# A fused decoder layer on eight cores: TensorE subtracts the row maximum in place of GpSimd, the feed-forward rounding is placed anew, and the instruction orders are planned anew

## The chip, the cores and the metric

The kernel is written in Bass for one Trainium2 chip and runs on all 8 of its cores. Each core computes 4 of the 32 sequences by itself; the cores don't exchange data. The metric is the device time in microseconds (us) of the slowest core; several executions are given by their median. Beside it stands one execution taken by the hardware profiler, whose span runs from the first to the last instruction of its slowest core.

## What is computed

The reference is one post-norm decoder layer for x and ctx, both 32 x 128 x 128 float32 (sequence, token, channel). Cut to what matters:

```python
x = layernorm(x + mixer(x))          # RMS norm, 4-tap causal convolution, SiLU, projections, rotary values,
                                     # chunked decaying cumulative sum, head mix, gate, projection, + x
# cross attention, 16 heads of 8 channels
scores = Q @ K.T / sqrt(8)           # per head 128 x 128
keep the 32 largest of each row, all others -inf
A = softmax(scores); x = layernorm(x + (A @ V) @ Wo + bo)
# feed-forward, 128 -> 512 -> 128, every input rounded:
def fixed_quant(x, 8, frac): return clip(round(x * 2**frac), -128, 127) / 2**frac
h = fixed_quant(x, 8, 4) @ fixed_quant(w1, 8, 6).T + b1q
h = relu(fixed_quant(h, 8, 4))
x = layernorm(x + h @ fixed_quant(w2, 8, 6).T + b2q)
```

## The kernel before, in words

**Tiling.** A core holds its 4 sequences with the 128 tokens (or 128 channels) on the partitions. The mixer works in three groups: sequence 0, sequence 1, sequences 2 and 3 (`MIXER_GROUPS`). The attention works in 32 *units* (`UNITS`): a unit is a pair of heads of one sequence, so its scores are 128 x 256, and sequence b has the units 8b to 8b+7. The output part (attention projection, norm, feed-forward, norm) works in three groups f: sequences 0 and 1 (f = 0), sequence 2 (f = 1), sequence 3 (f = 2, `LAST`). The DMAs load everything at the start on SyncE's queue and one on ScalarE's; three stores of the output stand at the end.

**A unit u of the attention.** TensorE computes the scores (`scores`), ScalarE copies them to one of 8 slots of `sc_sb` (`scores_copy`, L1271). VectorE finds the 32 largest of each row in 4 rounds of two MAX8 and two MATCH_REPLACE8 (`top_round`, L843 and L863; ORDER's `top.n` is round n, unit n // 4); the last round of a unit has MAX8 alone. Then comes the mask: GpSimd subtracts the 32nd largest (`gaps`, L774), TensorE transposes that (`turn_gaps`), ScalarE takes its sign and the square of the sign (`signs`), TensorE turns these into a rank by two matmuls (`rank`), ScalarE makes a bar of it that is zero for the 32 kept ones and large for the others (`barred`, L1313). Beside it GpSimd subtracts the row's maximum (`falls`, L784), TensorE adds that, transposed, to a bank of zeros (`weigh`), then adds minus the bar (`bar_rest`), ScalarE takes the exponential and so copies the probabilities to `prT` (`exps`), and TensorE multiplies by V (`times_v`), which also gives the row sum by a column of ones. For the last two units (30 and 31) no ones column is there: ScalarE makes the row sums from the 32 largest (`sum_of_top`, L1291, with an accumulator), and V is already multiplied by Wo. Unit 31 is treated by itself: ScalarE computes the exponentials of all scores (`last_exps`, L1319); after the last round VectorE masks them (`probs_last`, L998), takes the reciprocal of the row sums (L1001), multiplies (L1005), TensorE transposes each head (`probs_turn`), ScalarE copies both (`exps.31`, `exps.32`, L1047), TensorE multiplies (`times_v.31`, `.32`), and with that the attention output of group 2 is complete.

**The output part of a group f.** Row moments of the attention's output, reciprocal root, x2 (the normalised rows), then rounding: clip to [-8, 127/16] (`clip_x2`, into q1), times 16 plus 1.5 * 2^23 (`x2_round`, into q2), transpose by TensorE (`xq_turn`), subtract the large number (`xqT_copy`), bias into the bank (`hidden_bias`), four matmuls (`hidden`), ScalarE adds the large number (`h_round`), GpSimd clips above (`clip_hidden`, L748), ScalarE subtracts and takes the relu (`relu`, L1407), matmuls (`ffn_out`), moments, norm, store. For f = 2 VectorE does the element work instead (L966, L974, L976, L984, L987), and ScalarE only the roots and copies.

**What sets the order.** Every engine runs its instructions in the order of its queue. The queues are all cut from one hand-over list `ORDER` of some 820 steps: each engine walks it and issues the steps that it has a function for. A planner made the list outside the kernel; it also holds fillers for TensorE, which compute nothing that is used: `warm.n` (start and end), `idle.n` and `pad.n` (between), each with its own number of 128x256 bf16 matmuls in `WARM`, `IDLE` and `PAD`. Semaphores alone hold an instruction back beyond that. In the tail ORDER has for TensorE: times_v.29, xq_turn.1, turn_gaps.30, hidden_bias.1, on_turn.2, rank.30, weigh.30, attn_out.2, bar_rest.30, ffn_residual.1, hidden.1, times_v.30, probs_turn.31, probs_turn.32, times_v.31, times_v.32; and for ScalarE: x2.1, barred.29, x2_round.1, exps.29, sum_of_top.30, ctx_copy.3, inverse.3, signs.30, last_exps.31, oT_copy.2, xqT_copy.1, barred.30, sum_of_top.31, exps.30, h_round.1, exps.31, exps.32. At the start the GpSimd queue has setup_idents, setup (L656 to L660), setup_keys (L640, L641), setup_marks (L679 to L684), rope_sum.0, vin.0, gate_cap.0.

## Time and profile before

| | |
|---|---|
| median of 3 runs | 137.29 us (137.18 to 140.33) |
| the profiled execution | 137.35 us |
| its span, slowest core (core 5) | 135.6 us |
| spans of the 8 cores | 134.0 to 135.6 us |
| outside the span | 1.75 us |
| busy in the span | PE 88%, weight loads 69%, DVE 86%, ACT 81%, POOL 65% |
| granted TensorE clock, mean | 0.985 on core 5 |

PE is TensorE, PEld its weight loads, DVE VectorE, ACT ScalarE, POOL GpSimd. A number like L843 is the line of the code that issued an instruction. A float32 matmul appears in the records as two (two passes), a transpose of float32 as one. Times of instructions overlap their successors by a fixed part of their latency, so the pace of an engine is read from the starts.

### The profile page before, as it was taken

Reading aid. Unit: us, or ns where it says so; the run is one execution under the profiler, and the core shown is the slowest. Engines: PE = TensorE matmul, PEld = TensorE weight load, DVE = VectorE, ACT = ScalarE, POOL = GpSimd, SP = SyncE. Lnnn points to the kernel's source line nnn. Section 1 sums busy time; section 2 is a strip of 40 time slices with the busy share of each in tenths; the row PEclk is TensorE's granted clock in tenths of the full one; section 3 lists DMA queues with packets and bytes.
Section 4 is the critical chain, followed back from the end, with each engine's and each line's share of the span. In section 5 each row is a group of like instructions: output and inputs, shape, how many; then the busy total and the mean of one; then the engine's idle time right before and its main releaser. Section 6 shows DMA issues by size and latency. Waiting matters only on the chain.

```text
span 135.6 us, 3339 instructions; the slowest of 8 cores (134.0 to 135.6 us)
## 1 busy us (share of the span) xinstructions
PE 119.6 (88%) x847; PEld 93.2 (69%) x847; DVE 117.2 (86%) x696; ACT 110.3 (81%) x361; POOL 87.9 (65%) x180
## 2 busy tenths in 40 slices
PE   5799989989867999999689998899999888898990
PEld 3577667768654967887477876777768767767770
DVE  5439498998999999999999999999999999993342
ACT  4268988998779689888998489979898999998651
POOL 7987357897799397997896348723848584450410
PEclk9999999999999999999998699999999999999998
DMA  3892000000000000000000000000000000010001
GB/s 70 166 265 85 2 5 5 0 0 0 0 2 5 0 0 0 2 0 7 0 0 0 5 2 2 2 0 0 5 2 0 0 5 0 2 39 2 5 0 39
DMA packets 3069, 2.46 MB, mean 18 GB/s; under 512 B 229, under 2 KB 2794, under 8 KB 3050
## 3 DMA queue, kind: packets, MB, share of 16 engines
q1 hardware_dynamic: 2906, 2.18, 6.5%
q8 instruction: 7, 0.11, 0.3%
q14 instruction: 12, 0.10, 0.3%
q10 hardware_dynamic: 144, 0.07, 0.2%
HBM read 1.99 MB, written 0.26 MB: 17 GB/s over the span
## 4 chain that ended last, share of the span: by engine, by line
PE 40%; ACT 24%; POOL 15%; DVE 9%; issue 9%; ACTq 0%; POOLq 0%
PE ps_probsT L1464 12%; PE ps_rank L1464 6%; PE ps_scores L1464 6%; PE ps_ctx L1464 5%; DVE top L843 4%; DVE rest L863 3%; ACT qT L1047 3%; PE ps_rank L1702 3%; ACT barredT L1313 3%; PE ps_e L1464 3%; PE ps_d L1464 3%; ACT prT L1330 2%; POOL fall L784 2%; ACT signT L1304 2%; POOL convdiag L656 2%
## 5 line engine op out<-in xcount | busy, mean ns | idle before, releaser
L843 DVE MAX8 top<-rest 128x8 f32<-128x128 f32 x192 | 45.9, 282 | 0.0
L863 DVE MATCH_REPLACE8 rest<-top,rest 128x128 f32<-128x128 f32 x130 | 35.0, 278 | 0.0
L784 POOL TENSOR_TENSOR fall<-sc_sb,top 128x256 f32<-128x256 f32 x31 | 19.5, 631 | 8.6 <-PE ps_probsT L1464 7.2
L774 POOL TENSOR_TENSOR gap<-sc_sb,top 128x256 f32<-128x256 f32 x31 | 19.1, 616 | 5.2 <-DVE top L843 2.7
L1464 PE MATMUL ps_scores<-kmaskT,qT 128*128 128x256 f32 x62 | 20.1, 407 | 0.1
L1464 PE MATMUL ps_probsT<-ident_sb,fall 128*128 128x128 f32 x124 | 19.5, 281 | 0.0
L1313 ACT ACTIVATE barredT<-ps_rank,cst 128x256 bf16<-128x256 f32 x31 | 14.7, 474 | 3.9 <-PE ps_rank L1464 3.0
L1464 PEld LDWEIGHTS ps_probsT<-ident_sb,fall 128*128 128x128 f32 x124 | 16.9, 198 | 0.9 <-issue 0.5
L863 DVE MATCH_REPLACE8 rest<-top,sc_sb 128x128 f32<-128x128 f32 x64 | 17.2, 277 | 0.0
L1464 PEld LDWEIGHTS ps_ctx<-vaug,prT 128*128 128x128 f32 x120 | 15.4, 191 | 0.6 <-ACT prT L1330 0.2
L843 DVE MAX8 top<-sc_sb 128x8 f32<-128x128 f32 x64 | 15.1, 278 | 0.7 <-ACT sc_sb L1047 0.7
L1464 PE MATMUL ps_ctx<-vaug,prT 128*128 128x9 f32 x120 | 15.0, 244 | 0.0
L1464 PE MATMUL ps_probsT<-half,zeros 128*128 128x256 bf16 x56 | 12.4, 276 | 2.9 <-ACT prT L1330 2.1
L1330 ACT ACTIVATE prT<-ps_probsT 128x256 f32<-128x256 f32 x31 | 11.8, 380 | 3.7 <-PE ps_probsT L1464 3.5
L1306 ACT ACTIVATE nonzeroT<-signT 128x256 bf16<-128x256 bf16 x31 | 12.9, 417 | 1.0
L1702 PE MATMUL ps_rank<-ident_sb,gap 128*128 128x128 f32 x62 | 12.5, 284 | 1.3 <-ACT barredT L1313 1.2
L1047 ACT ACTIVATE sc_sb<-ps_scores 128x256 f32<-128x256 f32 x31 | 11.7, 377 | 1.6 <-PE ps_scores L1464 1.6
L1304 ACT ACTIVATE signT<-ps_rank 128x256 bf16<-128x256 f32 x31 | 11.9, 384 | 0.7 <-PE ps_rank L1702 0.7
L1464 PEld LDWEIGHTS ps_probsT<-half,zeros 128*128 128x128 bf16 x56 | 5.8, 105 | 7.4 <-issue 4.0
L1464 PEld LDWEIGHTS ps_scores<-kmaskT,qT 128*128 128x128 f32 x62 | 9.6, 195 | 1.4 <-issue 1.0
L863 DVE MATCH_VALUE_LOAD rest<-top,rest 128x8 f32 x130 | 10.3, 79 | 0.0
L1702 PEld LDWEIGHTS ps_rank<-ident_sb,gap 128*128 128x128 f32 x62 | 7.2, 145 | 3.8 <-issue 2.8
(334 smaller groups left out, 282.4 us busy)
## 6 DMA issues: line engine op xcount, KB each, us to landing
w_sb<-in_w SPq DMA_DIRECT2D x2, 256.0 KB
wts<-in_weights SPq DMA_DIRECT2D x2, 192.0 KB, 5.2
win_sb<-in_in_proj_w SPq DMA_DIRECT2D x1, 256.0 KB, 5.5
cst<-in_late SPq DMA_DIRECT2D x1, 204.5 KB, 5.5
x_sb<-in_x SPq DMA_DIRECT2D x1, 192.0 KB, 6.8
ctx_sb<-in_ctx SPq DMA_DIRECT2D x1, 192.0 KB, 7.1
out<-out_sb SPq DMA_DIRECT2D x1, 128.0 KB, 1.9
out<-out_sb SPq DMA_DIRECT2D x2, 64.0 KB, 1.6
```

The lines of the kernel that those rows point to most:

```text
L656: st.done(g_.tensor_scalar(convdiag[:, j, :], ident, convw[:, j:j + 1], None, ALU.mult))
L774: g_.tensor_tensor(gap[:, u % MARKS, :, :], sc_sb[:, s, :, :], top[:, s, :, TOPK - 1:TOPK].broadcast_to([P, HG, S]), ALU.subtract)\
L784: g_.tensor_tensor(fall[:, u % MARKS, :, :], sc_sb[:, s, :, :], top[:, s, :, 0:1].broadcast_to([P, HG, S]), ALU.subtract)\
L843: ins = v.max(top[:, s, j, 8 * r:8 * r + 8], left(j))
L863: ins = v.match_replace(rest[:, u % RESTS, j, :], top[:, s, j, 8 * r:8 * r + 8], left(j), TAKEN)
L1047: return a.activation(out_, in_, ACT.Identity, bias=bias, scale=scale)
L1304: a.activation(signT[:, n, :], ps_rank[:, GAP_AT], ACT.Sign).then_inc(q["signs_made"], 1)
L1306: a.activation(nonzeroT[:, n, :], signT[:, n, :], ACT.Square).then_inc(q["nonzero_made"], 1)
L1313: a.activation(barredT[:, u % MARKS, :], ps_rank[:, RANK_AT], ACT.Relu, bias=rank_from)\
L1330: ins = a.activation(out_, in_, ACT.Exp, scale=SCALE)
L1464: return t.matmul(out_, lhsT, rhs, start=start, stop=stop)
L1702: ins = t.transpose(ps_rank[:, token(j)], gap[:, u % MARKS, j, :], ident)
```

## The change

- `falls` goes from GpSimd, with its tile `fall` and its semaphore. `weigh` now transposes the scores themselves (`sc_sb`) into the bank and adds, for each head, one more matmul: the row maximum spread over 128 columns against `minus`, a negated identity.
- The feed-forward rounding is written with fewer steps: x2 is made 16 times as large at once (a constant in the root), so one instruction rounds and clips above, on GpSimd for f = 0 and 1 and on VectorE for f = 2; the bound below is a relu at -128 in `xqT_copy`, and the missing 128 is added to the hidden bank by matmuls with a tile `lowest` of -128. The hidden values of f = 0 are relued by ScalarE, clipped and rounded by GpSimd in two steps (`clip_hidden`, `round_hidden`); those of f = 1 and 2 are done by VectorE.
- For unit 31 the masking instruction gives the row sum by its accumulator output; `sum_of_top.31` goes. The last of the two probability copies is on VectorE (`last_copy`).
- A slot of `sc_sb` is free for a new `scores_copy` once `bar_rest` of the old unit is done, no longer once `falls` is.
- ORDER, WARM, IDLE and PAD are new. The setups of GpSimd come in the order setup_idents, setup_keys, setup_marks (with one instruction more for `minus`), setup, rope_sum.0, setup_mix.0, vin.0, gate_cap.0.

```diff
-WARM = (8, 1, 2, 2, 3, 6, 7, 5, 3, 2, 3, 18, 3, 9,)
-IDLE = (9, 12, 5, 2, 6, 1, 3, 4, 1, 3, 3, 2, 5,)
-PAD = (9, 4, 2, 2, 2, 6,)
+WARM = (8, 1, 1, 2, 12, 4, 7, 4, 3, 11, 5, 9,)
+IDLE = (5, 2, 6, 2, 1,)
+PAD = (6,)
...
+    xs.0 setup_idents.0 squares.0 rms.0 setup_keys.0 warm.0 x_turn.0 setup_marks.0 warm.1 xs_turn.0 xn.0 warm.2
+    ctx_turn.0 conv.0 ctxT_copy.0 warm.3 project_kv.0 wqc.0 setup.0 conv_exp.0 wqc_copy.0 conv_cap.0 warm.4
+    project_dt.0 xT_copy.0 conv_sigmoid.0 k_copy_low.0 silu.0 dt_exp.0 project_values.0 kw.0 dt_cap.0 rope.0 bias.0
...
+    top.121 bar_rest.28 out_rstd.0 turn_gaps.29 times_v.27 top.122 exps.28 out_offset.0 signs.29 neg_max.30
+    weigh.29 top.123 out.0 top.124 rank.29 times_v.28 x2.1 neg_max.31 barred.29 gaps.30 top.125 last_exps.31
+    idle.3 bar_rest.29 turn_gaps.30 clip_x2.1 exps.29 top.126 signs.30 idle.4 times_v.29 hidden_bias.1 top.127
+    ctx_copy.3 weigh.30 inverse.3 sum_of_top.30 normalise.3 probs.31 on_turn.2 xq_turn.1 rank.30 oT_copy.2
+    xqT_copy.1 attn_out.2 barred.30 bar_rest.30 exps.30 ffn_residual.1 hidden.1 exps.31 times_v.30 clip_hidden.1
+    probs_turn.31 probs_turn.32 exps.32 warm.8 times_v.31 times_v.32 ffn_out.1 hidden_bias.2 attn_sum.2 out_sum.1
+    warm.9 xq_turn.2 attn_rstd.2 out_mean.1 out_spread.1 x2.2 out_rstd.1 clip_x2.2 out_offset.1 xqT_copy.2 out.1
+    warm.10 hidden.2 ffn_residual.2 clip_hidden.2 warm.11 ffn_out.2 out_sum.2 out_rstd.2 out.2
...
@@ GpSimd @@
+                st.done(g_.tensor_scalar(minus[:, :], ident, -1.0, None, ALU.mult))
...
-                g_.tensor_scalar(q1[:, w, :], x2[:, w, :], 127.0 / 16, -8.0, ALU.min, ALU.max)\
-                    .then_inc(o[f].sem("q1_ready"), 1)
+                g_.tensor_scalar(q2[:, w, :], x2[:, w, :], MAGIC, MAGIC + 127.0, ALU.add, ALU.min)\
+                    .then_inc(o[f].sem("q2_ready"), 1)
...
-                    g_.tensor_scalar(hu[part_], hr[part_], MAGIC + 127.0, None, ALU.min)\
+                    g_.tensor_scalar(hu[part_], hr[part_], 127.0, MAGIC, ALU.min, ALU.add)\
...
+                    g_.tensor_scalar(hq[part_], hu[part_], -MAGIC, None, ALU.add).then_inc(o[f].sem("hq_ready"), 1)
...
-            def falls(u):
-
-                s = u % SLOTS
-                g_.wait_ge(q["top8_ready"], u + 1)
-
-                wait(g_, q["probsT_ready"], u - MARKS + 1)
-                g_.tensor_tensor(fall[:, u % MARKS, :, :], sc_sb[:, s, :, :],
-                                 top[:, s, :, 0:1].broadcast_to([P, HG, S]), ALU.subtract)\
-                    .then_inc(q["falls_made"], 1)
@@ VectorE @@
-                st.done(v.tensor_scalar(q1[:, w, :], x2[:, w, :], 127.0 / 16, -8.0, ALU.min, ALU.max))
-                st.wait()
-                v.tensor_scalar(q2[:, w, :], q1[:, w, :], 16.0, MAGIC, ALU.mult, ALU.add)\
+                v.tensor_scalar(q2[:, w, :], x2[:, w, :], MAGIC, MAGIC + 127.0, ALU.add, ALU.min)\
...
                     st.done(v.scalar_tensor_tensor(masked[:, j, :], rest[:, u % RESTS, j, :], TAKEN,
-                                                   ex[:, j, :], ALU.is_le, ALU.mult))
-                v.wait_ge(q["sums_ready"], UNITS - FOLDED)
+                                                   ex[:, j, :], ALU.is_le, ALU.mult,
+                                                   accum_out=sums[:, u - FOLDED, j:j + 1]))
+                st.wait()
...
+            def last_copy(p):
+
+                u, heads = piece(p)
+                v.wait_ge(q["probsT_ready"], p + 1)
+                v.wait_ge(q["pv_done"], u - RING + 1)
+                v.tensor_copy(prT[:, u % RING, heads[0], :], wide(probsT_bank(p), heads))\
+                    .then_inc(q["last_copied"], 1)
...
+                elif step == "clip_hidden" and n > 0:
+                    quantise_hidden(n)
...
+                elif step == "exps" and n == PIECES - 1:
+                    last_copy(n)
@@ ScalarE @@
-                wait(a, q["falls_made"], u - SLOTS + 1)
+                wait(a, q["probsT_ready"], u - SLOTS + 1)
...
-            def x2_round(f):
...
-                copy(xqT[:, cols(which)], wide(HEADS_BANK[f], which), bias=minus_magic[:, :])\
+                a.activation(xqT[:, cols(which)], wide(HEADS_BANK[f], which), ACT.Relu, bias=minus_lowest[:, :])\
...
-            def relu(f):
...
@@ TensorE @@
-                t.wait_ge(q["falls_made"], u + 1)
+                s = u % SLOTS
+                t.wait_ge(q["top8_ready"], u + 1)
...
                 for j in range(HG):
-                    mm(ps_probsT[:, token(j)], fall[:, u % MARKS, j, :], ident, start=False, stop=False)
+                    mm(ps_probsT[:, token(j)], sc_sb[:, s, j, :], ident, start=False, stop=False)
+                    mm(ps_probsT[:, token(j)], top[:, s, j, 0:1].broadcast_to([P, P]), minus[:, :],
+                       start=False, stop=False)
...
+                    for c in range(per):
+                        mm(b[:, n_tok * c:n_tok * (c + 1)].rearrange("p (b s) -> p b s", s=S), w1T[:, per * n + c, :],
+                           lowest[:, :].unsqueeze(1).broadcast_to([P, len(OUTPUT_GROUPS[f]), S]),
+                           start=False, stop=False)
```

## Rows read from the trace of the kernel before

**Rows 1.** Windows of the whole span: stretch, length, busy per engine, clock, DMA

```profile
0.00:17.40 17.40, 14.57 (x81) 10.49 (x81) 9.54 (x29) 10.81 (x41) 12.55 (x50) 1.00 0.47 115
17.40:122.00 104.60, 95.37 (x685) 75.01 (x684) 103.17 (x653) 91.78 (x294) 73.10 (x127) 0.98 0.01 3
122.00:135.60 13.60, 9.67 (x82) 7.67 (x82) 4.50 (x15) 7.68 (x28) 2.26 (x4) 0.97 0.04 11
```

**Rows 2.** Timeline of VectorE: start, duration, instruction, idle before and releaser

```profile
21.10 0.49 DVE L843 MAX8 top<-sc_sb 128x8 f32<-128x128 f32 x2 [0.46 <-ACT sc_sb L1047]
...
24.22 0.47 DVE L843 MAX8 top<-sc_sb 128x8 f32<-128x128 f32 x2
...
31.51 0.17 DVE L930 TENSOR_TENSOR_SCAN carr<-fade,seeds 128x4 f32<-128x4 f32 x1 [0.68 <-POOL seeds L566]
```

**Rows 3.** Windows of three stretches, to compare VectorE with GpSimd busy and not

```profile
38.00:44.00 6.00, 3.98 (x26) 2.66 (x24) 6.00 (x40) 5.16 (x17) 5.75 (x7) 1.00 0.01 4
86.00:92.00 6.00, 5.52 (x46) 4.40 (x44) 6.00 (x40) 4.86 (x18) 2.21 (x5) 1.00 0.01 1
74.00:80.00 6.00, 6.00 (x40) 5.21 (x39) 6.00 (x39) 3.68 (x11) 2.75 (x6) 0.76 0.01 3
```

**Rows 4.** Timeline of TensorE inside a unit: the pace of its instructions

```profile
109.91 0.27 PE L1464 MATMUL ps_probsT<-half,zeros 128*128 128x256 bf16 x1
110.02 0.61 PE L1464 MATMUL ps_probsT<-ident_sb,fall 128*128 128x128 f32 x4
110.46 0.60 PE L1464 MATMUL ps_scores<-kmaskT,qT 128*128 128x256 f32 x2
```

**Rows 5.** Groups of TensorE's instructions, 17.4 to 122 us: busy, mean ns, idle before

```profile
L1464 PE MATMUL ps_probsT<-ident_sb,fall 128*128 128x128 f32 x120 | 18.9, 281 | 0.0
...
L1464 PE MATMUL ps_probsT<-half,zeros 128*128 128x256 bf16 x55 | 12.1, 277 | 2.9 <-ACT prT L1330 2.1 <-POOL fall L784 0.5
...
L1464 PE MATMUL ps_ctx<-half 128*128 128x256 bf16 x56 | 8.2, 272 | 0.0
```

**Rows 6.** Groups of GpSimd's instructions: count, busy, mean ns, idle before, releasers

```profile
L784 POOL TENSOR_TENSOR fall<-sc_sb,top 128x256 f32<-128x256 f32 x31 | 19.5, 631 | 8.6 <-PE ps_probsT L1464 7.2 <-DVE top L843 1.2
...
L748 POOL TENSOR_SCALAR hu<-hr 128x512 f32<-128x512 f32 x3 | 4.4, 1489 | 4.8 <-ACT hr L1047 4.8
```

**Rows 7.** Timeline of the start: GpSimd's setup, ScalarE's key copy, VectorE's scan

```profile
9.54 0.54 POOL L680 TENSOR_SCALAR bar<-ident_sb 128x128 bf16<-128x128 f32 x1
...
9.15 0.81 ACT L1047 ACTIVATE kmaskT<-ps_ctx,bkmask,vec 128x128 f32<-128x128 f32 x2 [0.35 <-POOL bkmask L641]
...
12.71 0.42 DVE L930 TENSOR_TENSOR_SCAN fin<-shrink,vin 128x128 f32<-128x128 f32 x1
```

**Rows 8.** Timeline of the end: GpSimd, ScalarE, VectorE

```profile
120.00 0.63 POOL L774 TENSOR_TENSOR gap<-sc_sb,top 128x256 f32<-128x256 f32 x1
...
122.56 0.68 ACT L1319 ACTIVATE ex<-sc_sb,negmax 128x128 f32<-128x128 f32 x2
...
124.63 0.39 ACT L1330 ACTIVATE prT<-ps_probsT 128x256 f32<-128x256 f32 x1
...
123.35 0.49 DVE L998 SCALAR_TENSOR_TENSOR masked<-rest,ex 128x128 f32<-128x128 f32 x2 [1.43 <-ACT ex L1319]
124.75 0.17 DVE L1001 RECIPROCAL last_rden<-sums 128x2 f32<-128x2 f32 x1 [0.90 <-ACT top_exps L1291]
124.95 0.48 DVE L1005 TENSOR_SCALAR pr<-masked,last_rden 128x128 f32<-128x128 f32 x2
127.03 0.30 DVE L954 BATCH_NORM_STATS2 bst<-ps_e 128x6 f32<-128x128 f32 x1 [1.60 <-PE ps_e L1464]
...
128.84 0.23 DVE L976 TENSOR_SCALAR q<-q 128x128 f32<-128x128 f32 x1
130.38 0.69 DVE L984 TENSOR_SCALAR hu<-ps_scores 128x512 f32<-128x512 f32 x1 [1.31 <-PE ps_scores L1464]
131.11 0.43 DVE L987 TENSOR_SCALAR hq<-hu 128x512 bf16<-128x512 f32 x1
```

233 lines of the change are left out of this document (114 added, 119 removed).

## The prediction

> **What bounds the kernel now.** The first view to read is the windows over the whole span, cut at the first and the last round of the top-32 search. It has three stretches [rows 1]. In the middle one, 104.6 us of 135.6, VectorE is busy 103.2 us, so nothing that another engine saves there moves the end unless it removes one of VectorE's 1.4 us of waits. TensorE has 95.4 us busy there, but its times overlap. ScalarE has 91.8 and GpSimd 73.1. The second view is VectorE's own timeline [rows 2]. One unit to the next takes 24.22 - 21.10 = 3.12 us, and 32 such units are 100 us; the scans of the mixer take the rest. Its waits in the loop are 0.46 us for the first copied scores and 0.68 us for `seeds`, plus some 0.2 us that the windows leave. The last view is the timeline of the end [rows 8]: after the rounds stop at 121.92 us VectorE waits 1.43 us for ScalarE's exponentials of unit 31 and 0.90 us for its row sums. So the span is a serial start of 17.4 us, a VectorE-bound middle and a serial end of 13.7 us.
>
> **The change part by part.**
>
> *GpSimd's subtraction goes.* It is 31 instructions of 0.631 us, 19.5 us of GpSimd's 73.1 [rows 1, 6]. GpSimd doesn't bound, so this is worth 0 by itself; what can come of it is a shorter `seeds` wait. In the new list, however, the scan that waits is again one round behind the state scan, and GpSimd still has `gaps.3` and `dt_cap.2` ahead of `seed.1`. The bounds are 0 and -1.14 us (both named waits gone) [rows 2]; the first needs scores that come by the same chain as before, so I take -0.4, half and a bit of the `seeds` wait. Upwards the bound belongs to TensorE, below.
>
> Whether GpSimd slows VectorE is visible in two stretches. With GpSimd busy 5.75 of 6 us VectorE does 40 instructions, and with 2.21 of 6 us it does 40 as well [rows 3]. So I take 0 for contention. The Trainium skill (SBUF — State Buffer, Terms) says that the two share a port pair held for a full instruction, so that "the loser fully blocks"; taken alone it would promise a faster VectorE loop once 19.5 us of GpSimd work go. By that rule, the trace disagrees for MAX8 and MATCH_REPLACE8.
>
> *TensorE's added matmuls.* Four more float32 records a unit. Four records of 128 columns take 110.46 - 110.02 = 0.44 us, one bf16 filler 0.11 us [rows 4]. 31 units x 0.44 = 13.6 us are added; the matmuls with -128 add four of 256 columns for f = 0 and four of 128 for f = 1, 0.7 us. Fillers in the middle go from 56 + 25 = 81 to 16 + 6 = 22 (IDLE and PAD; the other 30 of the 55 zero matmuls [rows 5] are `weigh`'s own), which gives 59 x 0.11 = 6.5 us back. Now the capacity: 685 records [rows 1] at 0.11 are 75 us, and the float32 records of 256 columns, 2 for the scores of each of 31 units [rows 4] and a dozen of the mixer, take twice that, 8 more: 83 of 104.6 us. After: 83 + 14.3 - 6.5 = 91 us. TensorE stays below VectorE, with 14 us free instead of 22. The scores run units ahead of VectorE (8 slots), which covers late instructions; the new release of a slot comes some 5 us after the old one would, 1.5 of the 7 units, and is hidden too. If the cover is gone, every late score is a VectorE wait. I take 0; the bounds are 0 and +7.8 us, the whole net addition.
>
> *Start.* GpSimd now does `setup_keys` ahead of `setup`. Today ScalarE waits 0.35 us for it, and its two key copies from 9.15 to 9.96 stand in front of `dt_exp` [rows 7]: freed by at most 0.35, by 0.1 as I take it, since the projection ends about then. Against it: `minus` costs 0.54 us (as `bar` does) and `setup_mix.0` about as much, both now ahead of `vin.0`, which the scan at 12.71 needs [rows 7]; `squares.2` is now ahead of `gate_sigmoid.0` and `ctxT_copy.1` ahead of `mixer_rstd.0` on ScalarE. GpSimd's 1.1 us lie mostly in the slack that it has while VectorE works from the capped step to that scan; without that slack they would all be on the path. I let 0.2 of it all through. Together +0.1, bounds -0.35 and +1.1.
>
> *End.* Unit 31 first. `last_exps.31` moves ahead of `signs.30`, so VectorE masks at 121.95 and not 123.35; the row sum comes from the masking instruction, so the 0.90 us wait goes. Its probabilities, ended at 125.43, could end 1.4 + 0.9 = 2.3 us earlier [rows 8], near 123.2. The accumulator output is not shown on VectorE before; its bounds are 0 and, by the shortest VectorE instruction there, twice the reciprocal's 0.17 us [rows 8], and it is hidden by what follows. The Trainium skill (VectorE: DVE Perf Modes, Two Vector instructions with no wait between them) says that such an operation is two instructions, the main one and an accumulator read; by it the 2.3 would be some 0.2 to 0.3 less.
>
> What is late next is unit 30: its probabilities are copied at 124.63, and in TensorE's queue the transposes of unit 31 stand behind `bar_rest.30`, `hidden.1` and `times_v.30`. Its chain starts with `gaps.30`, which GpSimd began at 120.00 though VectorE had unit 30's rounds done at 118.2 (121.92 less the 3.12 of a unit and the two replacements that only the last unit has, 0.5): it stood behind x2's rounding, and now goes ahead of it. That gives up to 1.3 us. Then `signs.30` no longer waits for `sum_of_top.30`, but `rank.30` stands behind `on_turn.2`, and so behind `normalise.3`, and `barred.30` behind two copies. I take 0.8 us, so unit 30's copy is at 123.8. Then comes a new piece on VectorE: the hidden values of f = 1, 0.69 + 0.43 = 1.1 us by the f = 2 rows, in front of the last copy. `hidden.1` ends near 124.4, VectorE is free at 125.5, the copy (0.3 by half of ScalarE's 256 columns in 0.39 and its fixed part) ends at 125.8. The last matmuls follow, about 0.6 as four such records last [rows 4], and the moments start at 126.4 in place of 127.03, a gain of 0.65. Bounds: 0 (the order of unit 30 gives nothing and the 1.1 us eat the rest) and 2.2.
>
> Then the rounding of x2 for f = 2 is one instruction in place of two, -0.25 us on the path [rows 8]. The matmuls with -128 for f = 2 lie in front of the fillers, which are cut from 18 to 11, and cost 0; without that cover 0.2. `round_hidden.0` costs GpSimd two instructions of up to 1.49 us [rows 6] at round 105 of 128; what they feed is needed only by `out_sum.0` five rounds later and by no unit: 0.
>
> **The sum.** +0.1 (start) - 0.4 (waits in the loop) + 0 (TensorE) - 0.65 (unit 31 and 30) - 0.25 (rounding) = -1.2 us. The profiled execution took 137.35 us (135.6 and 1.75 around it), so 136.15; it lies 0.06 above the median of the runs, so the forecast is 136.1 us.
>
> **The rivals.**
>
> *A, the end runs straight.* If the planner's order lets unit 30 finish as early as VectorE's probabilities, the end gains 2.2 + 0.25, and with both waits of the loop gone 1.0 more: 137.3 - 3.4 = 133.9 us. For it: each wait removed is on the path in the rows. Against it: three engines must all be free at the right tenth, and 1.1 us of new work stand on VectorE itself.
>
> *B, TensorE takes over the bound (slower).* Net 7.8 us on an engine that must keep its order. Its granted clock had a mean of 0.76 in one stretch of 6 us (between the levels 2.4 and 1.2 GHz) in which it was busy throughout [rows 3]; that costs it (1 - 0.76) x 6 = 1.4 us, today hidden behind VectorE. In the stretches where the mixer's last group and the feed-forward run beside the units, scores could come late. From 1.2 us of waits for scores on, the change loses. With half of the 7.8 us showing: 137.3 - 1.2 + 3.9 = 140.0; in a milder form 138 to 139. Against it: 14 us are free on the average and the scores run ahead.
>
> *C, nothing of the end arrives.* Unit 30 is no earlier and VectorE's new piece sits on the path: only 0.25 and part of the loop's waits, 136.9 us. For it: ScalarE's queue between 118 and 125 us is full.
>
> *D, the shared port.* VectorE's loop gets faster with GpSimd's 19.5 us gone. One per cent of 104.6 us would be 1.0 us, so 135.0 us. The same count in both stretches [rows 3] leaves it next to no chance. This is the rule of the Trainium skill's SBUF page weighed above, taken at its word.
>
> **How the numbers follow.** Forecast 0.50, A 0.17, B 0.12, C 0.19, D 0.02. The forecast's own range is 135.3 to 136.8. For eight in ten I reach down into A and up over C and the mild half of B: 134.0 to 138.2. Two per cent of 137.3 is 2.75 us, about what a measurement of this kernel can tell from no change; the lines are 134.55 and 140.05. Faster by more: most of A and a little of the forecast's lower edge, 0.16. Slower by more: the hard half of B, 0.05. Between them 0.79.
>
> **What would show each step.** Right: the windows show a middle of 103.5 to 104.6 us with VectorE's waits at or below 1.4; TensorE has about 124 more records of `ps_probsT` and 59 fewer fillers; the mask of unit 31 starts within 0.1 us of the last round; the moments start 4.3 to 4.7 us after that round (5.1 now); one rounding instruction ahead of `xq_turn.2`. Wrong: VectorE waits for `sc_sb` more than twice (B); the moments come under 3.6 us after the last round (A) or at 5 (C); the first round starts later than 17.9 us or before 17.1; MAX8 below 0.275 us on the mean (D).

## The result and the profile after

The changed kernel takes 139.07 us (median of 4, 138.97 to 139.88), 1.016 times the kernel before, 95% interval 1.011 to 1.021: slower and clear of noise, though whether by 2% is not settled. The forecast was 136.1 us, with a range of 134.0 to 138.2: the change was to gain, it lost, and the time lies above the range. In some executions of every version the cores of one die run at a lower clock and the time is longer; ratios are taken from the others alone, medians from all. The profiled execution took 138.97 us; its slowest core, core 3, has a span of 137.2 us.

The windows of core 3 after, cut like [rows 1] (columns as there):

```profile
0.00:18.60 18.60, 15.52 (x86) 11.89 (x87) 9.72 (x30) 10.75 (x41) 13.09 (x49) 1.00 0.42 107
18.60:122.65 104.05, 98.75 (x744) 81.94 (x742) 102.72 (x653) 89.50 (x285) 59.35 (x99) 1.00 0.01 3
122.65:137.20 14.55, 10.93 (x95) 8.55 (x94) 5.59 (x20) 6.43 (x26) 0.77 (x3) 0.99 0.03 10
```

The middle is 0.55 us shorter, start and end are 1.2 and 0.95 us longer. In the middle VectorE is busy all but 1.3 us (1.4 before). TensorE has 59 records more (124 for the maximum came, 59 fillers went; some records are missing from each trace) and is busy 98.8 of 104.0 us. In the profile's chain that ended last, TensorE's `ps_probsT` was 12% and TensorE 40% in all; now:

```profile
PE 66%; ACT 18%; issue 6%; DMA 4%; DVE 3%; SPq 1%; POOL 1%; ACTq 0%
PE ps_probsT L1458 23%; PE ps_scores L1458 9%; PE ps_ctx L1458 7%; PE ps_rank L1458 7%; PE ps_d L1458 6%; PE ps_rank L1696 4%; DMA wts<-in_weights 4%; PE ps_e L1458 3%; PE ps_b L1458 3%; ACT barredT L1322 3%; ACT qT L1062 2%; ACT kmaskT L1062 2%; ACT signT L1313 1%; ACT prT L1341 1%; PE ps_c L1458 1%
```

Yet VectorE hardly waits for TensorE in the loop. VectorE's waits between 18.6 and 122.65 us are one line (0.7 + 0.7 us on core 5 before):

```profile
DVE top L846 <- ACT sc_sb L1062: 1.3, 3, 0.5
```

So the loss isn't there. The timelines of the end, of VectorE and then of GpSimd, TensorE and ScalarE, answer to [rows 8]:

```profile
119.03 0.47 DVE L846 MAX8 top<-sc_sb 128x8 f32<-128x128 f32 x2
...
122.65 0.28 DVE L999 SCALAR_TENSOR_TENSOR masked<-rest,ex 128x128 f32<-128x128 f32 x1
122.86 0.08 DVE L999 DVE_READ_ACCUMULATOR masked<-rest,ex 128x1 f32 x1
...
123.39 0.48 DVE L1007 TENSOR_SCALAR pr<-masked,last_rden 128x128 f32<-128x128 f32 x2
127.01 0.69 DVE L985 TENSOR_SCALAR hu<-ps_b 128x512 f32<-128x512 f32 x1 [3.14 <-PE ps_b L1458]
...
128.07 0.28 DVE L1015 COPY prT<-ps_scores 128x128 f32<-128x128 f32 x1
128.94 0.30 DVE L957 BATCH_NORM_STATS2 bst<-ps_e 128x6 f32<-128x128 f32 x1 [0.58 <-PE ps_e L1458]
...
130.50 0.23 DVE L977 TENSOR_SCALAR q<-x 128x128 f32<-128x128 f32 x1
...
134.86 0.41 DVE L969 TENSOR_SCALAR out_sb<-ps_d,mv,rs 128x128 f32<-128x128 f32 x1 [0.60 <-ACT rs L1095]
...
119.79 0.62 POOL L789 TENSOR_TENSOR gap<-sc_sb,top 128x256 f32<-128x256 f32 x1
...
123.48 0.27 PE L1458 MATMUL ps_probsT<-half,zeros 128*128 128x256 bf16 x1
...
124.70 0.27 PE L1458 MATMUL ps_rank<-signT,by_sign 128*128 128x256 bf16 x1
...
126.57 0.40 PE L1458 MATMUL ps_b<-xqT,w1T 128*128 128x128 bf16 x4
...
127.31 0.27 PE L1745 MATMUL ps_probsT<-ident_sb,pr 128*128 128x128 f32 x1
...
126.30 0.39 ACT L1341 ACTIVATE prT<-ps_probsT 128x256 f32<-128x256 f32 x1 [0.52 <-PE ps_probsT L1458]
```

Both waits of VectorE on unit 31 are gone, and its probabilities are done 1.6 us earlier than in [rows 8]. Then it waits 3.14 us: TensorE works through unit 30 (`zeros` at 123.48, rank at 124.70), and what VectorE needs next stands behind that. Unit 30's copy to `prT` is at 126.30, where it was at 124.63.

**Two measures.** Profile rows give two figures that make runs comparable. The *tail* is from the start of unit 31's first MAX8 to the start of the moments (L957): here 128.94 - 119.03 = 9.91 us, and 125.41 - 118.18 = 7.23 us on core 6 before. The *lag* of unit u is the start of ScalarE's copy of its probabilities to `prT` minus the start of VectorE's first MAX8 on unit u+1: how far the mask chain is behind the search, for unit 30 after 126.30 - 119.03 = 7.3 us. Core 6 before, VectorE and then ScalarE:

```profile
118.18 0.48 DVE L843 MAX8 top<-sc_sb 128x8 f32<-128x128 f32 x2
...
121.80 0.50 DVE L998 SCALAR_TENSOR_TENSOR masked<-rest,ex 128x128 f32<-128x128 f32 x2
...
125.41 0.30 DVE L954 BATCH_NORM_STATS2 bst<-ps_e 128x6 f32<-128x128 f32 x1 [1.59 <-PE ps_e L1464]
...
123.02 0.38 ACT L1330 ACTIVATE prT<-ps_probsT 128x256 f32<-128x256 f32 x1
```

In us:

| | unit 0 | 6 | 12 | 18 | 23 | 24 | 29 | 30 | tail |
|---|---|---|---|---|---|---|---|---|---|
| before, core 5 (slowest) | 7.2 | 12.7 | 10.9 | 8.0 | 7.5 | 8.9 | 5.0 | 6.4 | 8.8 |
| before, core 4 (core 6 for the tail) | 7.2 | 12.7 | 10.9 | 6.4 | 6.0 | 7.4 | 3.4 | 4.9 | 7.23 |
| after, core 3 | 6.2 | 8.2 | 8.7 | 8.2 | 8.2 | 9.9 | 6.0 | 7.3 | 9.91 |

This shows two things that the page of the slowest core hides. Before, the chain comes far behind and catches up, from 12.7 to 6.0 us at unit 23; after, it stays at 8 to 9 us from unit 6 to unit 23. What follows changes the lag by about as much in both. And the core whose rows were shown is not the norm: core 5 gained 1.6 us of lag at its clock of 0.76 [rows 3] and kept it to the end. Its wait of 1.43 us for the exponentials came with that lag: on core 6 the masking starts 3.62 us after unit 31's first MAX8, without a wait, and after it is 3.62 us as well (122.65 - 119.03). Against cores 4 and 6 the tail is 2.7 us longer, against core 5 it is 1.1.

### The profile page after: what moved, and what is told of

It is laid out like the page before. It is cut to its first block, busy times and chain, and to the rows that moved or that the text cites. A ratio compares the mean times of both kernels' runs of the same rounds, so it can differ in the third digit from the quotient of the medians.

```text
span 137.2 us, 3419 instructions; the slowest of 8 cores (136.3 to 137.2 us)
## 1 busy us (share of the span) xinstructions
PE 125.2 (91%) x919; PEld 102.4 (75%) x919; DVE 118.0 (86%) x701; ACT 106.7 (78%) x350; POOL 73.2 (53%) x151
## 4 chain that ended last, share of the span: by engine, by line
PE 66%; ACT 18%; issue 6%; DMA 4%; DVE 3%; SPq 1%; POOL 1%; ACTq 0%
PE ps_probsT L1458 23%; PE ps_scores L1458 9%; PE ps_ctx L1458 7%; PE ps_rank L1458 7%; PE ps_d L1458 6%; PE ps_rank L1696 4%; DMA wts<-in_weights 4%; PE ps_e L1458 3%; PE ps_b L1458 3%; ACT barredT L1322 3%; ACT qT L1062 2%; ACT kmaskT L1062 2%; ACT signT L1313 1%; ACT prT L1341 1%; PE ps_c L1458 1%
## 5 line engine op out<-in xcount | busy, mean ns | idle before, releaser
L1458 PE MATMUL ps_probsT<-minus,top 128*128 128x128 f32 x124 | 24.0, 275 | 0.0
L1458 PE MATMUL ps_probsT<-ident_sb,sc_sb 128*128 128x128 f32 x124 | 23.9, 275 | 0.0
L1458 PE MATMUL ps_scores<-kmaskT,qT 128*128 128x256 f32 x62 | 19.4, 395 | 0.8 <-issue 0.5
L1458 PEld LDWEIGHTS ps_probsT<-minus,top 128*128 128x128 f32 x124 | 18.8, 192 | 0.0
L1458 PEld LDWEIGHTS ps_probsT<-ident_sb,sc_sb 128*128 128x128 f32 x124 | 18.6, 190 | 0.1
L1458 PE MATMUL ps_probsT<-barredT,bar 128*128 128x256 bf16 x31 | 8.5, 275 | 1.6 <-ACT barredT L1322 1.3
L1458 PE MATMUL ps_probsT<-half,zeros 128*128 128x256 bf16 x37 | 9.2, 271 | 0.8 <-ACT prT L1341 0.3
```

The costliest lines, as they stand in the source:

```text
L1458: return t.matmul(out_, lhsT, rhs, start=start, stop=stop)
```

## The experiments

Theory 1: TensorE's added load holds the mask chain back, and the lag is paid after the last round. Theory 2: queue positions in the new orders do it. Theory 3: the clock: a TensorE with gaps loses it on single cores. Theories 4 to 6 came later and stand in the expectations of the runs that they were made for. A tail or lag without more is from a core with a mean clock of 0.988 or above. In the cuts of ORDER below only the steps of which the text speaks are left. All ratios are to the kernel before, in runs on the same chip (its medians there: 137.1 to 137.3).

**1. No added matmul.** The row maximum is not subtracted at all: this kernel leaves that work out.

```diff
-                    mm(ps_probsT[:, token(j)], top[:, s, j, 0:1].broadcast_to([P, P]), minus[:, :],
-                       start=False, stop=False)
```

> The kernel after, without the added matmul of the row maximum against the negated identity: the row maximum is not subtracted from the scores (left out), everything else and the order stay. Theory 1 (TensorE's added 0.44 us a unit saturates it, so the mask chain trails VectorE by 6 to 10 us and the trail is paid after the last round): the copy of unit 30's probabilities starts about 5 us or less after unit 31's first round instead of 7.3, the median falls by 2 to 2.6 us, ratio to the kernel before about 1.000. Theory 2 (the new order, with GpSimd's and ScalarE's waits in it, makes the late end whatever TensorE's load): the start of that copy moves by under 0.5 us, ratio stays at 1.012 to 1.018.

139.06 us (137.31 to 140.09, 10 runs), ratio 1.009 (1.004 to 1.014). In the profile, cores 0 and 3 with the full clock have spans of 134.4 and 134.2 us and core 0 a tail of 8.34; core 4 has 136.9 us at a clock of 0.974. Its windows of 100 to 135 us, against those of core 0:

```profile
100.00:122.00 22.00, 19.54 (x146) 15.26 (x145) 22.00 (x144) 18.83 (x67) 10.81 (x19) 0.95 0.03 8
122.00:135.00 13.00, 11.35 (x82) 8.94 (x81) 5.34 (x17) 5.07 (x20) 0.52 (x3) 0.83 0.02 6
```

```profile
100.00:122.00 22.00, 19.33 (x152) 15.12 (x150) 21.97 (x144) 19.14 (x69) 10.65 (x19) 1.00 0.03 8
122.00:135.00 13.00, 8.76 (x76) 6.66 (x73) 5.06 (x15) 4.50 (x17) 0.42 (x2) 1.00 0.04 11
```

Theory 1 holds on the full-clock cores: 2.2 us come back, 1.6 in the tail and 0.6 from the first round to unit 31's. On the slowest core the lower clock takes it again, so the median hardly moves.

**2. Without the fillers between first and last round.**

```diff
-IDLE = (5, 2, 6, 2, 1,)
-PAD = (6,)
+IDLE = (0, 0, 0, 0, 0,)
+PAD = (0,)
```

> The kernel after without the 22 fillers of TensorE in the middle (IDLE and PAD all 0; the warm-up and tail fillers stay). They are 22 x 0.11 = 2.4 us of TensorE's time, 16 of them from round 22 on. Theory 1: -0.3 to -1.5 us, ratio 1.005 to 1.013, unless the granted clock falls in a gap, which would show and cost. Theory 2: no change, ratio 1.016.

140.93 us, ratio 1.026 (1.015 to 1.037). Six cores have spans of 136.2 to 136.7 us, on the mean 0.3 less than the same cores after, with the same lags; cores 0 and 4 have 139.9 at a clock of 0.957. Core 0, 40 to 60 us:

```profile
40.00:60.00 20.00, 18.24 (x106) 15.08 (x106) 16.25 (x102) 14.10 (x43) 11.87 (x18) 0.76 0.01 1
```

VectorE is busy 16.25 of 20 us there. The fillers, 2.4 us of TensorE's time, cost nearly nothing on the other cores: work that lies in a gap is no load. And theory 3 has a case, two cores of eight.

**3. The subtraction back on GpSimd in the new order** (`falls.n` ahead of `bar_rest.n-1`), **and 4. the matmuls for the maximum in the old order** (the opposite edit to the kernel before, ORDER and fillers kept).

```diff
+                g_.tensor_tensor(fall[:, u % MARKS, :, :], sc_sb[:, s, :, :],
+                                 top[:, s, :, 0:1].broadcast_to([P, HG, S]), ALU.subtract)\
+                    .then_inc(q["falls_made"], 1)
...
-                    mm(ps_probsT[:, token(j)], sc_sb[:, s, j, :], ident, start=False, stop=False)
-                    mm(ps_probsT[:, token(j)], top[:, s, j, 0:1].broadcast_to([P, P]), minus[:, :],
-                       start=False, stop=False)
+                    mm(ps_probsT[:, token(j)], fall[:, u % MARKS, j, :], ident, start=False, stop=False)
```

> The kernel after with GpSimd's subtraction of the maximum back (31 instructions, each put in the list ahead of the bar of the unit before), and the added matmuls of the maximum gone; rounding, last row sums and the rest of the order stay. Theory 1: ratio to the kernel before 0.995 to 1.002, as GpSimd has room and TensorE's load is back to that of before less the fillers. Theory 2: ratio 1.012 to 1.02.

> The kernel before with only this part changed: GpSimd's subtraction gone, the scores themselves transposed and the maximum subtracted by the added matmuls; order and fillers of before (81 fillers in the middle stay). Theory 1: TensorE gets 13.6 us more in a stretch where it has some 20 us free by count but a saturated chain from unit 13 on: the trail at the end grows by more than in the kernel after, +3 to +6 us, ratio 1.02 to 1.045. Theory 2: as TensorE's load matters little, ratio 0.995 to 1.005.

149.54 us (1.089, 1.082 to 1.095) and 147.39 us (1.075, 1.069 to 1.081). What TensorE and VectorE waited for between 18 and 124 us, in the first of them (core 2), says why it can't be used for theory 1 (its cores also have clocks of 0.926 to 0.962):

```profile
PE ps_probsT L1470 <- POOL fall L799: 9.9, 8, 3.4
```

```profile
DVE top L858 <- ACT sc_sb L1074: 3.9, 3, 3.2
```

My place for `falls` was bad. The second has its loss in both parts: VectorE is busy 17.96 and 17.72 us of the two 20 us stretches from 40 to 80 us (core 4), the lag of unit 30 is 11.1 us and the tail 13.5.

**5. All of the change but the matmul and the orders** (orders and fillers of before, `falls` on GpSimd), **6. the row sum alone.**

```diff
-                                                   ex[:, j, :], ALU.is_le, ALU.mult))
-                v.wait_ge(q["sums_ready"], UNITS - FOLDED)
+                                                   ex[:, j, :], ALU.is_le, ALU.mult,
+                                                   accum_out=sums[:, u - FOLDED, j:j + 1]))
+                st.wait()
```

> The changed kernel with the subtraction of the row maximum back on GpSimd and with the orders and fillers of the kernel before; what stays of the change is the new rounding, unit 31's row sum by the accumulator, the f = 1 hidden values and the last probability copy on VectorE. Theory 1 (TensorE's 13.6 us of added matmuls keep the mask chain late): nothing of that load is here, so the trail after the last round is that of before or shorter: 0.25 us less by the rounding, up to 0.9 by the row sum, 1.1 more where VectorE's new piece shows; 136.3 to 137.5 us and spans of 133.5 to 135.5. Theory 2 (the new orders make the end late): the same, since the orders are the old ones. Theory 4 (the new VectorE pieces at the end are what costs): over 138 us, with the last copy behind hq in the trace.

> The kernel before with one part of the change: the masking instruction gives unit 31's row sum, ScalarE's sums of the 32 largest of unit 31 go. All theories: VectorE's wait of 0.84 to 0.90 us ahead of the reciprocal goes; unit 30's copy comes at most 0.6 us earlier, as ScalarE has two activations and two accumulator reads less ahead of it. If the end follows unit 30's copy, 0.2 to 0.6 us are gained (136.7 to 137.1), if it follows the probabilities of unit 31, 0.9 (136.4).

The row sum alone: 137.27 us, 1.001 (0.997 to 1.004); the tail is 7.23 us (core 0), as before. VectorE's `pr` is 0.8 us earlier, and its next wait is 2.39 us where it was 1.59:

```profile
122.54 0.48 DVE L1006 TENSOR_SCALAR pr<-masked,last_rden 128x128 f32<-128x128 f32 x2
125.41 0.30 DVE L954 BATCH_NORM_STATS2 bst<-ps_e 128x6 f32<-128x128 f32 x1 [2.39 <-PE ps_e L1465]
```

So VectorE's wait for the row sums was never on the path. The other run surprised: 142.24 us, 1.037 (1.032 to 1.043). Its lag equals that of before to 0.3 us up to unit 23 (6.3 us), and then is 10.5 at unit 24. GpSimd's timeline there, and that of the kernel before (both core 4):

```profile
101.40 3.93 POOL L756 TENSOR_SCALAR hu<-hr 128x512 f32<-128x512 f32 x2
105.40 2.95 POOL L768 TENSOR_SCALAR hq<-hu 128x512 bf16<-128x512 f32 x2
108.32 0.61 POOL L793 TENSOR_TENSOR gap<-sc_sb,top 128x256 f32<-128x256 f32 x1
```

```profile
101.54 2.95 POOL L748 TENSOR_SCALAR hu<-hr 128x512 f32<-128x512 f32 x2
104.45 0.62 POOL L774 TENSOR_TENSOR gap<-sc_sb,top 128x256 f32<-128x256 f32 x1
```

The new rounding of f = 0 holds GpSimd 6.9 us in place of 2.95, and a unit's threshold subtraction (`gap`, at 108.32 in place of 104.45) stands behind it.

**7. The maximum of one head alone (that of the other is left out), 8. unit 29's subtraction ahead of the offset.**

```diff
+                    if j == 0:
...
-    attn_offset.1 barred.28 gaps.29 weigh.28
+    barred.28 gaps.29 attn_offset.1 weigh.28
```

> The changed kernel with the added matmul for the first head of each unit alone: two records of 128 columns less a unit, 6.8 us of TensorE's time in all (the row maximum of the second head is left unsubtracted). Theory 1: on cores with the full clock half of what leaving out all of them gave (2.2 us), so spans of 135.2 to 135.9 and the last units' copies about 1 us nearer to VectorE; the slowest core with its clock decides the time, 138 to 139 us. Theory 2 (orders alone): spans of 136.3 to 137.2 as in the changed kernel. Theory 3 (gaps in TensorE's work cost clock on single cores): one to three cores with a granted clock of 0.97 to 0.99 that are 1 to 2 us longer than the others.

> The changed kernel with one step moved: GpSimd subtracts unit 29's threshold before it makes the offset of the second norm of f = 1, not behind it. In the changed kernel that subtraction stood 1 to 2.7 us behind its data. Theory 2 (queue waits make the late end): unit 29's and 30's copies come 0.5 to 1.5 us earlier and the time falls by as much, 137.6 to 138.6 us. Theory 1 (a saturated TensorE, paid after the last round): the chain is as late as before, 138.8 to 139.3 us, as TensorE has no gap that the earlier subtraction could use.

Half of the matmuls: 137.13 us, 1.001 (0.998 to 1.004), spans of 134.3 to 134.7 us at full clock, tail 8.34 (core 2, VectorE and then ScalarE), lag 5.7 at unit 30: as with none.

```profile
117.95 0.47 DVE L846 MAX8 top<-sc_sb 128x8 f32<-128x128 f32 x2
...
126.29 0.30 DVE L957 BATCH_NORM_STATS2 bst<-ps_e 128x6 f32<-128x128 f32 x1 [0.58 <-PE ps_e L1458]
...
123.64 0.38 ACT L1341 ACTIVATE prT<-ps_probsT 128x256 f32<-128x256 f32 x1 [0.52 <-PE ps_probsT L1458]
```

So the first 6.8 us of load are free and the second cost all, 1.6 us in the tail and 0.5 in the loop, where unit 7's wait for scores goes. The step moved: 138.59 us, 1.013 (1.008 to 1.018). That is at the edge of what theory 2 had forecast, but the tail of 9.86 and the lag of 7.2 at unit 30 (core 1) are those of after; what is gained is an earlier first round, 17.82 us for 18.20 as the mean of the cores, ahead of the step that was moved. This one queue position gives nothing; the orders as a whole are not cleared by it.

**9. Run 5 with f = 0 rounded as before, 10. the maximum as bf16 in the changed kernel.**

```diff
-                    g_.tensor_scalar(hu[part_], hr[part_], 127.0, MAGIC, ALU.min, ALU.add)\
+                    g_.tensor_scalar(hu[part_], hr[part_], MAGIC + 127.0, None, ALU.min)\
...
+                        a.activation(hq[part_], hu[part_], ACT.Relu, bias=minus_magic[:, :])\
...
+                    if u < FOLDED:
+                        high = top[:, s, j, 0:1].bitcast(BF16)[:, 1:2]
+                        mm(ps_probsT[:, token(j)], high.broadcast_to([P, P]), minus16[:, :], start=False, stop=False)
```

> The run with the code of the change, the subtraction on GpSimd and the old orders took 142.2 us. Here the hidden values of f = 0 are rounded as before (ScalarE adds the large number, GpSimd has one minimum, ScalarE the relu). Theory 5 (the two GpSimd passes of f = 0 with two operations in the first, 3.93 + 2.95 us in one block against 2.95, make the subtraction of unit 25's threshold 3.9 us late, and the chain never recovers): the lag of the chain at unit 24 is back at 7 to 7.5 us and the time at 136.5 to 138 us. If something else of the new code is at fault (the later release of a slot, the new VectorE piece of f = 1): 139 us or more.

> The changed kernel, but for units 0 to 29 the row maximum enters its matmul as the upper half of its float32 bits, read as bf16, against a bf16 negated identity: one record of 128 columns a head in place of two. The shift is the same for all of a row and so falls out of the softmax; nothing is left out. Half of the added TensorE load goes, as in the run with the maximum of one head alone. Theory 1: 137.0 to 137.6 us, full-clock cores with spans of 134.3 to 134.8. If the first half went for another reason (the data, or the number of records): 138 us or more.

The first: lag at unit 24 back at 7.7, 138.30 us (1.015, 1.008 to 1.022; its slowest core had a clock of 0.981, the others spans of 134.9 to 135.4). Its tail is 126.09 - 118.26 = 7.83 us (core 4), 0.6 more than before: 0.35 of it in the lag of unit 30 (5.2), 0.25 between that copy and the moments (2.65 us for 2.4), where VectorE's f = 1 piece now is. The second, with all of the computation in it: 137.31 us, 1.002 (0.999 to 1.006), tail 8.35, lag 5.7. It matches run 7 with a different half of the load, so it is the size of the load that counts.

**11. Run 10 with f = 0 as before and run 8's edit, 12. that with half of one group of early fillers.**

```diff
-WARM = (8, 1, 1, 2, 12, 4, 7, 4, 3, 11, 5, 9,)
+WARM = (8, 1, 1, 2, 6, 4, 7, 4, 3, 11, 5, 9,)
```

> As the run with the maximum in bf16, and with unit 29's threshold subtraction ahead of the offset, and the f = 0 hidden values rounded as before (one GpSimd pass of 2.95 us in place of 6.9, two relus of 0.6 us each more on ScalarE). Theory 5: the jump of the lag at unit 24, 1.6 us, goes to under 0.7, and what is left of it at the end falls; 136.3 to 137.0 us. Theory 1 alone (the end of the lag is set by TensorE over the last units, whatever stood in between): as the bf16 run, 136.8 to 137.6.

> As the run before it in this list, with 6 in place of 12 fillers ahead of the projection of dt (WARM[4]). The first round of the top-32 search comes 0.4 to 1.2 us earlier on cores where the fillers ran at 0.21 us each (the projection then waits for the 9.24 us at which its input is ready, not for the fillers' end at 10.24), and nothing else moves: 135.6 to 136.6 us, faster than the kernel before by 0.5 to 1.2 %. If the fillers hold the granted clock, the following stretch has a lower one and the gain is lost.

Both expectations fell: 138.71 us (1.014, 1.010 to 1.018) and 140.51 (1.018, 1.009 to 1.027, from two of its six executions, 138.33 and 140.11). In the new order ScalarE is as full as GpSimd is in the old one. The two relus put 1.32 us into its queue, and the lag at unit 24 is 9.5 where it was 8.4, with unit 30 at 6.7 for 5.7 (core 1):

```profile
103.22 1.32 ACT L1414 ACTIVATE hq<-hu,minus_magic 128x512 bf16<-128x512 f32 x2
```

With 6 fillers the first round came at 17.7 to 18.1 us on six cores and at 20.3 and 20.5 on two (17.7 to 18.6 with 12). That the fewer fillers did it is not shown: run 5, with the fillers of before, has one core at 20.98.

**13. and 14. The f = 1 piece and unit 30's steps moved, in run 10's kernel; 15. run 4 without its fillers.**

```diff
-    times_v.30 clip_hidden.1 probs_turn.31 probs_turn.32 exps.32 times_v.31 times_v.32 ffn_out.1 attn_sum.2
-    x2.2 clip_x2.2 xqT_copy.2 hidden.2 ffn_residual.2
+    times_v.30 probs_turn.31 probs_turn.32 exps.32 times_v.31 times_v.32 attn_sum.2
+    x2.2 clip_x2.2 clip_hidden.1 xqT_copy.2 hidden.2 ffn_out.1 ffn_residual.2
```

> The run with the maximum in bf16 (137.3 us), with one more edit: VectorE's two instructions on the hidden values of f = 1 (1.1 us) stand behind the rounding of x2 of f = 2 in place of ahead of the last probability copy, and what hangs on them on the other engines follows. Theory 6 (that piece stands on the path: its bank comes at 124.36 us, the copy of the last probabilities only at 125.42): the moments come 0.6 to 0.9 us earlier, 7.4 to 7.8 us behind the start of unit 31 in place of 8.35, 136.4 to 136.8 us. If unit 30's own chain sets the moments whatever VectorE does: 8.2 us or more, and 137.2.

> The run with the maximum in bf16, with a new order of the last units' steps: rank.30 and barred.30 directly behind weigh.30, x2 and the feed-forward of f = 1 behind unit 30's copy, the transposes of unit 31 ahead of unit 30's product, VectorE's f = 1 piece as in the run before it in this list. Theory 1 with what it implies (the end of the chain is a matter of what stands in front of unit 30 on TensorE and ScalarE): moments 6.7 to 7.2 us behind the start of unit 31 (7.23 before, 9.84 changed), spans of 132.8 to 133.8 on cores with the full clock, 135.5 to 136.3 us: 0.7 to 1.3 % faster than the kernel before. If the chain is as slow wherever its steps stand: 137 us.

> The kernel before with its own orders and TensorE's added matmuls for the row maximum, without the 81 fillers between the first and the last round (9 us of TensorE's time). With the fillers it took 147.4 us. Theory 1 (what counts is TensorE's load): 9 of 13.6 us of the load are taken back, so 139 to 141 us where the clock holds. Theory 2 (the old order puts the new matmuls where they block, the load is not the point): 144 us or more. Theory 3: cores whose granted clock drops to 0.95 to 0.98 stand out by 2 us or more.

Run 13: 138.73 us (1.013, 1.007 to 1.020), tail 8.18 for 8.35: unit 30's copy to the moments is 2.4 us again, and its lag 0.1 more. Run 14: 139.03 us (1.014, 1.010 to 1.018), tail 7.82. Both lose behind the moments, where f = 1's late steps stand ahead of f = 2's: from the moments to the last `out_sb` 6.58 and 8.14 us for 5.93. Theory 6 had the place right and the size wrong, 0.25 us for 0.6 to 0.9. Run 15: 149.93 us (1.092, 1.086 to 1.097), 2.5 us more than with fillers, at clocks of 0.964 to 0.986; the core with 0.986 has 144.6 us, where run 4's cores have 144.5 to 146.3. So in the old order 9 us less of load give nothing back, and theory 1 alone doesn't explain run 4.

**16. and 17. Both moves together.** In run 10's kernel, TensorE's steps at the end are now

```diff
-    idle.4 times_v.29 hidden_bias.1 weigh.30 on_turn.2 xq_turn.1 rank.30 attn_out.2 bar_rest.30
-    ffn_residual.1 hidden.1 times_v.30 probs_turn.31 probs_turn.32 times_v.31 times_v.32 ffn_out.1
+    times_v.29 weigh.30 rank.30 hidden_bias.1 on_turn.2 xq_turn.1 bar_rest.30 attn_out.2
+    hidden.1 probs_turn.31 probs_turn.32 times_v.30 times_v.31 times_v.32 ffn_residual.1 ffn_out.1
```

ScalarE makes `barred.30` ahead of two copies, and both last copies are on ScalarE again; run 17 puts `attn_rstd.2` ahead of `out_sum.1` and has 4 fillers for 11.

> The run with the maximum in bf16, with the last units' steps in another order: rank.30 directly behind weigh.30 on TensorE, barred.30 ahead of two copies on ScalarE, hidden.1 and the transposes of unit 31 ahead of unit 30's product, the residual of f = 1 behind the last products, and both last probability copies on ScalarE again, so that VectorE's f = 1 piece (1.1 us) lies beside them. The f = 1 steps stay ahead of those of f = 2, unlike in the two runs that moved them. If unit 30's place in the queues and the new VectorE piece are what is left of the late end: moments 7.2 to 7.5 us behind the start of unit 31 (8.35 with the maximum in bf16 alone), 6.3 us from the moments to the last instruction of the norm, spans of 133.0 to 133.8 us at full clock and 135.6 to 136.6 us, a ratio of 0.990 to 0.997 to the kernel before. If the end again finds something else: 8 us and 137.2.

> The run before this one (136.35 us) had its moments 7.13 us behind the start of unit 31, but 2.30 us from the moments to x2's rounding in place of 1.56: ScalarE stood behind the row sum of f = 1, which waits for VectorE's f = 1 piece. Here ScalarE's root for f = 2 comes first, and 4 fillers in place of 11 stand ahead of the transpose. If that wait is the whole of the 0.75 us: 1.55 us from the moments to the rounding, spans of 132.3 to 133.5 us at full clock, 135.3 to 136.0 us, a ratio of 0.985 to 0.993. If the order of the root is of no matter: a ratio of 0.998 as before.

Run 16: tail 124.76 - 117.63 = 7.13 us (core 0), from unit 30's copy to the moments 1.95 us, 136.35 us (136.10 to 137.70, 12 runs; before 137.28 beside it), ratio 0.998 (0.994 to 1.001). Run 17: tail 7.06 and 1.57 us from the moments to the rounding (core 5), spans from 133.3 us, 137.21 us (135.68 to 137.51), ratio 0.998 (0.994 to 1.003). VectorE in run 17, core 5:

```profile
117.50 0.47 DVE L847 MAX8 top<-sc_sb 128x8 f32<-128x128 f32 x2
...
124.56 0.30 DVE L958 BATCH_NORM_STATS2 bst<-ps_e 128x6 f32<-128x128 f32 x1 [0.29 <-PE ps_e L1455]
```

With these edits the median is 1.9 to 2.7 us below the change as given, but not measurably below the kernel before. In run 17's profile the slowest core is core 7, with 135.5 us at a clock of 0.95 from 100 to 122 us; such a core decides the time in seven of its twelve executions and in half of those of the kernel before. In the others the times are 135.7 to 136.1 us, for 136.3 to 136.5 before.

## Why the prediction was wrong

**Its terms and what they measured.** For cores near the full clock, where the mean of six spans before is 134.4 us and of the eight after 136.75 (start and loop from one execution each):

| | predicted | measured | from |
|---|---|---|---|
| start | +0.1 | +0.4 | first MAX8, mean of 8 cores: 17.78, after 18.20 |
| waits in the loop | -0.4 | -0.4 | first MAX8 to unit 31's: 100.73, after 100.39 |
| TensorE's matmuls | 0 | +1.6 in the tail, +0.5 in the loop (inside the row above) | after against runs 7 and 10 |
| end without that | -0.65 | +1.1 | tails of runs 7 and 10, 8.34, against 7.23 |
| rounding | -0.25 | -0.3 | moments to `out_sb`: 6.22, after 5.92 |

0.4 - 0.4 + 1.6 + 1.1 - 0.3 = +2.4 us, and the spans differ by 2.3. The slowest cores differ by 1.6 only, as core 5 had its own loss before.

**The step that failed first: "I take 0" for TensorE.** It cost 2.1 us on a core at full clock, 1.6 in the tail and 0.5 in the loop: runs 7 and 10 give back just that, run 1 gives back 2.2. The count of the load was good: 83 to 91 us by pace, inside the stretch. The sentence behind it, that late scores would show a lack of cover, looked at the wrong queue. The scores did run ahead (1.3 us of waits). What is late is the mask chain. It also passes through one bank in turn: `weigh.u` may start only when the copy of unit u-1 has emptied `ps_probsT`. TensorE after (core 3, unit 9 to 10) and before (core 6, unit 8 to 9), from one `bar_rest` to the next:

```profile
59.98 0.27 PE L1458 MATMUL ps_probsT<-barredT,bar 128*128 128x256 bf16 x1
...
61.02 0.27 PE L1458 MATMUL ps_probsT<-half,zeros 128*128 128x256 bf16 x1
61.13 0.38 PE L1458 MATMUL ps_probsT<-ident_sb,sc_sb 128*128 128x128 f32 x2
61.35 0.39 PE L1458 MATMUL ps_probsT<-minus,top 128*128 128x128 f32 x2
...
62.97 0.28 PE L1458 MATMUL ps_probsT<-barredT,bar 128*128 128x256 bf16 x1
```

```profile
59.24 0.27 PE L1464 MATMUL ps_probsT<-barredT,bar 128*128 128x256 bf16 x1
...
60.08 0.27 PE L1464 MATMUL ps_probsT<-half,zeros 128*128 128x256 bf16 x1
60.18 0.61 PE L1464 MATMUL ps_probsT<-ident_sb,fall 128*128 128x128 f32 x4
...
61.62 0.28 PE L1464 MATMUL ps_probsT<-barredT,bar 128*128 128x256 bf16 x1
```

These turns take 2.99 and 2.38 us, but turns differ from unit to unit (the one from 9 to 10 takes 2.69 before). Their mean from unit 12 to 18 is 2.99 us after and 2.48 before, and VectorE makes a unit in 3.11: before, the chain gains 0.6 us a turn on VectorE, after 0.1, as the table of lags says. Run 1, though, with none of the added matmuls, has a mean of 2.91 there, and its lag falls from 8.4 to 7.5 us only, where before it falls from 10.9 to 6.4. Run 9, with the code of the change but the old orders, has a mean of 2.44. So most of the lost catching up in this stretch is not the load's but the new orders'. What the load adds is the difference of the lags after and in run 1: 0.7 us at unit 18, 1.4 at unit 23, 1.6 at unit 30. That half of the load gives back all that it costs is shown; that it does so through the one bank is not, as no run had a second.

**The second: the end**, -0.65 forecast and +1.1 measured without the added load. Of the 1.1, 0.9 us are the lag of unit 30 (5.7 in runs 1 and 7, 4.8 before), and nearly that much is there long before the end: at unit 23 it is 6.8 and 6.0. Run 9, with the old orders, has 6.3 and 5.2, so 0.5 us are the new orders' and theory 2 is right to this extent; 0.35 come from the rest of the new code. Which step of the orders holds the chain back between units 12 and 23 stays open. The other 0.25 us are VectorE's f = 1 piece, priced at 1.1 (unit 30's copy to the moments: 2.65 us for 2.4, in run 13 2.4 again). "`gaps.30` gives up to 1.3", of which the sum took 0.8, failed too: the subtraction did move (119.79, 0.76 us behind unit 31's start), but from unit 29 to 30 the lag grows by 1.3 us where it grew by 1.4. The signs of unit 30 are ready by 123.1, and its rank waits until 124.70 behind `hidden_bias.1` and `on_turn.2`, which the prediction names and does not price; runs 14 and 16 moved them and the lag went from 5.7 to 5.2. The rest of the step is unit 31's own gain of 2.3 us. 1.4 of it was a wait that core 5 had and cores 4 and 6 had not, and the row sum's 0.9 us was worth nothing (run 6), as TensorE's queue reaches unit 31's transposes no earlier.

**Third, a small one: `round_hidden.0` at 0.** In the old order it costs 2.8 us of lag at unit 24 (10.5, in run 9 7.7), 3.9 at unit 30 (9.1, 5.2) and 3.9 us of time (142.24, 138.30). In the new order it costs little: from unit 23 to 24 the lag grows by 1.7 us, before by 1.4, and the work back on ScalarE was worse (run 11). It was priced by who needs its output, not by what stands behind it on GpSimd. The clip ahead of it, with an addition more, also took 1.97 us an instruction where it took 1.48.

**Right:** the rounding, and the loop's -0.4 us as a number, in part by luck: in run 7 the loop is 0.9 us shorter than before, and the added load takes 0.5 of that again. `carr`'s 0.68 us is gone, and a third wait for scores came, 1.3 us in all. Rival B named the engine and the right side, but put its price in VectorE's waits for scores ("more than twice": three, 1.3 us) and had a chance of 0.12. Rival D, the shared port, did not come: MAX8 took 280 and 277 ns, before 282 and 278, with 13.8 us less of GpSimd's work in the middle. The prediction had also taken the block too widely. The Trainium skill (SBUF — State Buffer, Who interferes with whom) says that a VectorE instruction with at most one SBUF input, outside the 2-port modes, does not contend with GpSimd; MAX8 has one input, and the trace agrees with that. The masking has its accumulator read as an instruction of 0.08 us, so the Trainium skill's statement (VectorE: DVE Perf Modes, Two Vector instructions with no wait between them) that there are two agrees with the trace; the 0.2 to 0.3 us estimated in the prediction was two reads of 0.08 us, off the path.

## What to carry to other kernels

An engine with idle time on the mean can still hold back a chain that nobody waits for until the end. Measure how far each stage trails the bounding engine, unit by unit: a lag that no longer falls is paid once, after the last unit, and no wait in the loop shows it. Before pricing an edit against the slowest core, look whether that core is typical; and price work moved to an engine by what is queued behind it there.
